# Routed experts: slot table summed on TensorE, gathers with direct indices, weight quantiser in the first part

### What is the reference?

```python
logits = x @ router_w.T                      # (T, 64)
topk_w, topk_ids = top_k(softmax(logits), 8)
topk_w = topk_w / sum(topk_w)
onehot = flat_e[:, None] == arange(64)
pos = cumsum(onehot, axis=0)[arange(N), flat_e] - 1   # place of a token in its expert
valid = pos < 128
idx = where(valid, flat_e * 128 + pos, 64 * 128)
xb = zeros(...).at[idx].set(x[tok])          # gather the rows of each expert
h = silu(xb @ w_gate) * (xb @ w_up)
y = h @ w_down
routed = segment_sum(y[safe] * flat_w * valid, tok)
...
def _weight_quant(w):                        # 256 x 1024, three matrices
    scale = 1.0 / clip(mean(abs(w)), 1e-5)
    return clip(round(w * scale), -1, 1) / scale
```

### What does the change do?

Instead of writing rows to memory, each chunk builds two one-hot operands: `at_slot` (token x place) and `chosen` (token x expert, times token number plus one, and times weight), and TensorE sums their products into a 128 x 128 block, which VectorE adds to `slots` in the chip's memory. The indices come from `slots` by three small operations. The indirect DMAs take columns of `idx_all` as they are, without copies, and GpSimd's expert loop is unrolled. The quantiser's steps are part of the first woven part. Weight loads are issued at other points.

```diff
+        def load_matrix(n):
+            if n:
+                sp.wait_ge(*seen_by("quant", n - 1)[2]("q"))
+            sp.dma_start(wtmp[:], ins["w_bit"][:, n * KD * INNER:(n + 1) * KD * INNER]).then_inc(w_loaded["bit"], 16)
...
+    Q8_AT = [(24.0, 1.0), (44.0, 1.0), (64.0, 1.0)]
...
+        def quantise(n):
+            V.tensor_reduce(wsum[:, col], wtmp[:], AX.X, ALU.add, apply_absolute_value=True).then_inc(*done("sum"))
...
+            V.tensor_scalar(wtmp[:], wtmp[:], wsc[:, col], ROUND, ALU.mult, ALU.add).then_inc(*done("r"))
+            yield 8.5
+            dve.wait_ge(*DVE("r"))
+            V.tensor_scalar(wtmp[:], wtmp[:], ROUND, 1.0, ALU.subtract, ALU.min).then_inc(*done("s"))
+            yield 11.0
+            dve.wait_ge(*DVE("s"))
+            V.tensor_scalar(wq_b[NB_W[n]], wtmp[:], -1.0, None, ALU.max).then_inc(*done("q"))
...
@@ rec_sp
         front_done(sp)
+        for name in ("mlstm", "low"):
+            load_weights(sp, name)
...
@@ moe_pe, end of a chunk
+                pe.wait_ge(*POOL("aw1"))
+                pe.wait_ge(*DVE("B1"))
+                for b in range(BC):
+                    for k in range(TOPK):
+                        last = nc.tensor.matmul(bk[3][:, 0:2 * NE], at_slot[lane][:, b, k, :], chosen[lane][:, b, k, :],
+                                                start=b == 0 and k == 0, stop=b == BC - 1 and k == TOPK - 1)
+                last.then_inc(*done("tab"))
...
@@ moe_pool
-                for b in range(BC):
-                    for k in range(TOPK):
-                        pool.indirect_dma_start(table[:, :], bass.IndirectOffsetOnAxis(ap=slot[lane][:, b, k:k + 1], axis=0),
-                                                rows_w[lane][:, b, k, :], None).then_inc(scattered, 16)
-                pool.wait_ge(scattered, (2 * i + lane + 1) * (16 * BC * TOPK))
-                pool.sem_inc(slots_free, 1)
+                    nc.gpsimd.tensor_tensor(chosen[lane][:, b, :, 0:NE], same[lane][b][:], over(lg1[lane][:, b, :], TOPK), ALU.mult).then_inc(*done(f"at{b}"))
+                    nc.gpsimd.tensor_tensor(chosen[lane][:, b, :, NE:2 * NE], same[lane][b][:], over(gates1[lane][:, b, :], TOPK), ALU.mult).then_inc(*done(f"aw{b}"))
...
-            for u in range(2):
-                nc.gpsimd.tensor_copy(gidx[:, 2 * par + u:2 * par + u + 1], idx_all[:, bass.ds(2 * pair + u, 1)]).then_inc(gidx_set, 1)
-            pool.wait_ge(gidx_set, 2 * pair + 2)
...
-                                        bass.IndirectOffsetOnAxis(ap=gidx[:, 2 * par + u:2 * par + u + 1], axis=0)).then_inc(gathered[par][u], 16)
+                                        bass.IndirectOffsetOnAxis(ap=idx_all[:, 2 * pair + u:2 * pair + u + 1], axis=0)).then_inc(gathered[par][u], 16)
...
-        with pool.Fori(0, NE // RING) as o:
-            for q in QS:
-                pair = o * (RING // 2) + q
...
-                for u in range(2):
-                    nc.gpsimd.tensor_copy(sidx[:, u:u + 1], idx_all[:, bass.ds(2 * pair + u, 1)]).then_inc(sidx_set, 1)
-                pool.wait_ge(sidx_set, 2 * pair + 4)
+        for pair in range(NE // 2):
...
@@ moe_dve
-                    nc.vector.tensor_tensor(same[lane][:], same[lane][:], over(gates1[lane][:, b, :], TOPK), ALU.mult).then_inc(*done(f"ew{b}"))
...
-                    nc.vector.tensor_reduce(weight[lane][:, b, :], same[lane][:], AX.X, ALU.add).then_inc(*done(f"wk{b}"))
...
-                dve.wait_ge(slots_free, c + 1)
...
+                for b in range(BC):
+                    nc.vector.tensor_tensor(same[lane][b][:], over(key[lane][:, b, :], TOPK), wide(mk[lane][:, b, :], NE), ALU.is_equal).then_inc(*done(f"eq{b}"))
+                    yield
+                    nc.vector.tensor_tensor(at_slot[lane][:, b], over(C("turned"), TOPK), wide(place_f[lane][:, b, :], P), ALU.is_equal).then_inc(*done(f"B{b}"))
+                    yield
...
+                nc.vector.tensor_tensor(slots[:].rearrange("p c e -> p (c e)"), bk[3][:, 0:2 * NE], slots[:].rearrange("p c e -> p (c e)"),
+                                        ALU.add).then_inc(*done("tab"))
...
-        quantise_dve()
```

More of the change, by code:

```diff
@@ L315, in own @@
         return tuple(Steps(sem(f"{name}_{engine}_steps")) for engine in ("tensor", "scalar", "vector", "gpsimd"))
-    STREAMS = {st: own(st) for st in ("proj", "attn", "mixed", "spike", "mlstm", "bit", "head", "mqa", "end")}
+    STREAMS = {st: own(st) for st in ("proj", "attn", "mixed", "spike", "quant", "mlstm", "bit", "head", "mqa", "end")}
     def stream(st, pe, act, dve, pool):
@@ L429, in block_program @@
            pool=["b", "e0", "e1", "c0", "c1", "drstd", "rstd"])
-    FRONT = ("proj", "attn", "mixed", "spike")
+    ROUND = 1.5 * 2.0 ** 23
+    KI = INNER // P
+    NB_W = ("wg", "wu", "wd")
+    QAT = 20648
+    wq_b = {n: area(f"q_{n}", [P, KD * INNER], QAT + k * 1024, BF16) for k, n in enumerate(NB_W)}
+    wtmp = area("wtmp", [P, KD * INNER], QAT + 3072)
+    wsum = area("wsum", [P, 3], QAT + 5120)
+    wsc = area("wsc", [P, 3], QAT + 5123)
+    winv = area("winv", [P, 3], QAT + 5126)
+    half_g, half_gu = area("half_g", [P, 1], QAT + 5129), area("half_gu", [P, 1], QAT + 5130)
+    id_b = area("id_b", [P, P], QAT + 5136, BF16)
+    stream("quant", pe=["sum"], act=[], dve=["sum", "mean", "sc", "inv", "r", "s", "q"], pool=[])
+    Q8_AT = [(24.0, 1.0), (44.0, 1.0), (64.0, 1.0)]
+    FRONT = ("proj", "attn", "mixed", "spike", "quant")
     front_stats = {"proj": (bnst[0], mv[0], veps[0]), "mixed": (bnst[1], mv[1], veps[1]), "spike": (bnst4, mv4, veps4)}
@@ L436, in block_program, with matrices, front_chunks @@
     K_AT = [at + TA + 12.0 for at in A_AT]
-    def front_chunks(a, j, m, k):
+    def matrices(work):
+        for n in range(len(NB_W)):
+            yield from timed(work(n), *Q8_AT[n])
+    def front_chunks(a, j, m, k, q=nothing):
         ones_at = [(at, 1.0) for at in A_AT]
-        woven(chunks(m, ones_at), chunks(k, [(at, 1.0) for at in K_AT]), chunks(a, ones_at), chunks(j, ones_at))
+        woven(chunks(m, ones_at), matrices(q), chunks(k, [(at, 1.0) for at in K_AT]), chunks(a, ones_at), chunks(j, ones_at))
     def front_done(eng):
-        for st in FRONT:
+        for st in FRONT[:-1]:
             for s in STREAMS[st]:
@@ L662, in spiking @@
             last.then_inc(*done("dec"))
-        front_chunks(attend, project, mixed, spiking)
+        def quantise(n):
+            yield 3.4
+            pe.wait_ge(*seen_by("quant", n)[2]("sum"))
+            nc.tensor.matmul(SPX[:, 0:1], ones[:], wsum[:, n:n + 1], start=True, stop=True).then_inc(*own_signals("quant", 0)("sum"))
+        front_chunks(attend, project, mixed, spiking, quantise)
     def scaled_rows(dst, c, done):
@@ L995, in spiking, with quantise @@
             yield from row_stats("spike", c, 61.5, 65.8)
-        front_chunks(attend, project, mixed, spiking)
+        def quantise(n):
+            PE, ACTS, DVE, POOL = seen_by("quant", n)
+            done = own_signals("quant", 2)
+            col = slice(n, n + 1)
+            yield 0.0
+            if n == 0:
+                V.tensor_copy(id_b[:], ident[:])
+            dve.wait_ge(w_loaded["bit"], n * 16 + 16)
+            V.tensor_reduce(wsum[:, col], wtmp[:], AX.X, ALU.add, apply_absolute_value=True).then_inc(*done("sum"))
+            yield 4.6
+            dve.wait_ge(*PE("sum"))
+            V.tensor_scalar(wsum[:, col], SPX[:, 0:1], 1.0 / (D * INNER), 1e-5, ALU.mult, ALU.max).then_inc(*done("mean"))
+            dve.wait_ge(*DVE("mean"))
+            V.reciprocal(wsc[:, col], wsum[:, col]).then_inc(*done("sc"))
+            dve.wait_ge(*DVE("sc"))
+            V.reciprocal(winv[:, col], wsc[:, col]).then_inc(*done("inv"))
+            yield 6.0
+            V.tensor_scalar(wtmp[:], wtmp[:], wsc[:, col], ROUND, ALU.mult, ALU.add).then_inc(*done("r"))
[5 more added lines that the diff above has]
+            V.tensor_scalar(wq_b[NB_W[n]], wtmp[:], -1.0, None, ALU.max).then_inc(*done("q"))
+        front_chunks(attend, project, mixed, spiking, quantise)
     RW = weights["rec"]
@@ L1270, in block_program @@
     key = [area(f"key{n}", [P, BC, NE], M0 + 768 + n * MOE_LANE) for n in range(2)]
-    same = [area(f"same{n}", [P, TOPK, NE], M0 + 896 + n * MOE_LANE) for n in range(2)]
+    same = [[area(f"same{n}{b}", [P, TOPK, NE], at) for b, at in enumerate(places)]
+            for n, places in enumerate(((EX0 + 2048, EX0 + 2560), (M0 + 896, M0 + 896 + MOE_LANE)))]
     pickb = [area(f"pickb{n}", [P, BC, NE], M0 + 1408 + n * MOE_LANE, BF16) for n in range(2)]
-    weight = [area(f"weight{n}", [P, BC, TOPK], EX0 + 3200 + 16 * n) for n in range(2)]
     seen = area("seen", [P, NE], M0 + 1472, BF16)
@@ L1278, in block_program @@
     mk = [area(f"mk{n}", [P, BC, TOPK], M0 + 1526 + n * MOE_LANE) for n in range(2)]
-    spill = [area(f"spill{n}", [P, BC, TOPK], M0 + 1542 + n * MOE_LANE) for n in range(2)]
-    slot = [area(f"slot{n}", [P, BC, TOPK], M0 + 1558 + n * MOE_LANE).bitcast(I32) for n in range(2)]
```

(89 more changed lines are left out.)

117 lines of the change are left out of this document (33 added, 84 removed).

### What does the profiler show before the change?

How to read it: one execution, slowest core, us unless ns; L and a number is a source line. 1 busy time by engine, 2 the same in 40 slices (tenths; PEclk the granted TensorE clock), 3 DMA queues, 4 the chain that set the end, 5 groups by cost and what they waited for, 6 DMA issues and landing times.

```text
span 2324.6 us, 35324 instructions
## 1 busy us (share of the span) xinstructions
PE 1762.6 (76%) x11966; PEld 1312.4 (56%) x12056; DVE 1026.1 (44%) x2787; ACT 705.2 (30%) x2204; POOL 607.5 (26%) x711
## 2 busy tenths in 40 slices
PE   6999999996568999534126777335788888988988
PEld 4777777764456665323114554223567677767866
DVE  2455555553431111644501111235577766766532
ACT  2433333342232111311002222111344344433454
POOL 1222212221000000266756666401122112221111
PEclk9999999997789999766659888755899998999999
DMA  4000000001020000103027777430000000000001
GB/s 187 5 6 1 6 6 6 1 1 38 27 91 0 0 0 0 72 10 91 1 46 202 193 192 205 107 137 16 5 16 13 14 16 8 10 8 3 4 1 36
DMA packets 83289, 103.54 MB, mean 45 GB/s; under 512 B 25824, under 2 KB 71776, under 8 KB 82400
## 3 DMA queue, kind: packets, MB, share of 16 engines
q1 hardware_dynamic: 66320, 84.44, 11.4%
q0 software_dynamic: 16864, 17.71, 4.4%
HBM read 84.56 MB, written 17.76 MB: 44 GB/s over the span
## 4 chain that ended last, share of the span: by engine, by line
PE 54%; DVE 14%; issue 9%; DMA 9%; POOL 7%; ACT 5%; SPq 0%; ACTq 0%; POOLq 0%; DVEq 0%; another core or an unknown queue 0%
PE bank L522 4%; POOL slot_table L1537 4%; DMA space<-normalised_rows,gather_rows 4%; PE bank L1091 3%; PE bank L1084 3%; PE bank L515 3%; PE bank L2134 3%; DMA routed_sum<-space,scatter_rows 2%; PE bank L2041 2%; PE bank L2087 2%; PE bank L1077 2%; PE bank L530 2%; PE bank L630 2%; PE bank L2096 1%; PE bank L604 1%
## 5 line engine op out<-in xcount | busy, mean ns | idle before, releaser
L1537 POOL DMA_INDIRECT slot_table<-space x128 | 132.6, 1036 | 90.7 <-issue 39.2
L2339 POOL TENSOR_TENSOR space<-space 128x512 f32<-128x512 f32 x64 | 66.5, 1040 | 324.1 <-DVE space L2605 324.1
L2265 ACT ACTIVATE space<-space 128x128 f32<-128x128 f32 x256 | 99.3, 390 | 113.5 <-DVE space L2601 113.4
L782 POOL TENSOR_TENSOR space<-space 128x512 f32<-128x512 f32 x64 | 66.2, 1039 | 227.8 <-DVE space L885 227.5
L702 ACT ACTIVATE space<-bank,space 128x128 f32<-128x128 f32 x256 | 90.0, 379 | 93.4 <-DVE space L879 93.4
L1590 POOL DMA_INDIRECT routed_sum<-space,scatter_rows x64 | 102.7, 1604 | 49.3 <-ACT space L1519 21.6
L1442 PE MATMUL bank<-ident,space 128*128 128x128 f32 x132 | 27.5, 313 | 106.3 <-DMA space<-normalised_rows,gather_rows 106.2
L1221 DVE TENSOR_TENSOR space<-space 128x32 f32 (+1 forms) x127 | 24.4, 192 | 188.4 <-ACT space L1157 188.4
L1084 PEld LDWEIGHTS bank<-space,w_even 128*64 128x64 f32 x2048 | 70.0, 137 | 54.1 <-DVE space L1221 54.1
L1721 DVE TENSOR_TENSOR space<-space,bank 128x192 f32<-128x192 f32 x64 | 22.7, 355 | 161.4 <-ACT space L1510 161.4
L1458 PE MATMUL bank<-space 128*128 128x384 f32 x256 | 91.8, 503 | 0.7 <-ACT space L1502 0.7
(11 more groups left out here) (389 smaller groups left out, 4407.6 us busy)
## 6 DMA issues: line engine op xcount, KB each, us to landing
space<-in_w_gate_up SPq DMA_DIRECT2D x32, 768.0 KB, 4.9
space<-in_w_down SPq DMA_DIRECT2D x32, 256.0 KB, 5.2
ctxT<-in_ctxT SPq DMA_DIRECT2D x24, 256.0 KB, 2.8
w_even<-in_w_mqa SPq DMA_DIRECT2D x1, 5380.0 KB, 17.7
routed_sum<-zrow SPq DMA_DIRECT2D x2, 2176.0 KB, 11.7
space<-in_w_down SPq DMA_DIRECT2D x32, 128.0 KB, 5.5
space<-routed_sum SPq DMA_DIRECT2D x16, 256.0 KB, 3.4
w_odd<-in_w_spike SPq DMA_DIRECT2D x1, 3253.0 KB, 18.8
```

What stands on the lines that cost most here:

```text
L1537: pool.indirect_dma_start(table[:, :], bass.IndirectOffsetOnAxis(ap=slot[lane][:, b, k:k + 1], axis=0), rows_w[lane][:, b, k, :], None).th ...
L2265: last = nc.scalar.activation(prob4[:, t % 4, j, :], masked[:, t % 2, j, :], ACT.Exp, bias=sm4[:, 0, t % 4, j:j + 1], accum_out=sm4[:, 1, ...
```

### What were the times without the change?

| what | value |
|---|---|
| time, median of 3 | 2328.34 us |
| time of the profiled execution | 2326.61 us |
| its span | 2324.6 us |
| PE busy | 1762.6 us (76%) |
| DVE busy | 1026.1 us (44%) |
| ACT busy | 705.2 us (30%) |
| POOL busy | 607.5 us (26%) |
| PE busy in the first part, 0 to 530 us | 485.11 of 530 us |
| PE, DVE, POOL busy in 960 to 1140 us (routing) | 66.27, 86.18, 100.15 of 180 us |
| PE, DVE, POOL busy in 1210 to 1450 us (experts) | 181.74, 45.04, 160.62 of 240 us |
| granted clock in those three stretches | 0.98, 0.64, 0.89 |
| DMA share in those three stretches | 0.07, 0.19, 0.77 |

### What was predicted before the run?

The prediction took routing to be bound by GpSimd's small indirect writes and the waits for them to land, not by TensorE. Its terms summed as 2328 - 55 - 18 + 7 = 2262 us, range 2236 to 2286.

### Did it help?

The kernel now needs 3.0% more time.

| | before | after |
|---|---|---|
| time, median | 2328.99 us (2325.02 to 2484.35, 4 runs) | 2398.98 us (2392.56 to 2403.12, 4 runs) |
| ratio | | 1.0304, 95% interval 1.0272 to 1.0336: slower |
| span of the profiled execution | 2324.6 us | 2390.6 us |
| PE busy | 1762.6 us | 1951.0 us |
| granted clock, mean | 0.872 | 0.823 |

The kernel became 3% slower, where 3% faster had been forecast. Of the 23 timed executions of the kernel before, 7 took 2483.56 to 2492.61 us, those with a recorded mean clock at 0.799 to 0.802; every ratio leaves them out, while a median of times given beside its number of runs includes them.

What follows compares the result with a forecast made beforehand.

Steps and rivals of the forecast that it cites:

- two weight loads ahead of the recurrence's context: Recurrence: two weight loads issued ahead of its context cost about 4 us; no other cost was named there.
- worst case: Routing pair 57 us at half clock, GpSimd stalling on unrolled code, quantiser costing its full 19 us: 2345 us; slower 0.02.
- 175 instead of 230 gives 55 us: Routing to first gather: four pairs of about 43 us make 172, plus about 3 for index arithmetic and gather issue.
- The step of 33 us a pair without scatters: Routing: first transposes of the first and second pairs of chunks start 33.13 us apart, before any scatter holds them back.
- The 32 one-hot products: Routing, each pair: 32 matmuls of 128 columns behind the shared expert's last ones, 0.27 us each, about 8.5 us.
- The expert loop without index copies: Expert loop: two index copies and an issue go, 1.1 us and some loop overhead over some 14 laps, about 18 us.
- The quantiser in the first part: First part: 19 us of VectorE work, hidden behind scatters before, costs about 3 us where TensorE is busy 485 of 530.

### Why was the prediction wrong?

**The main cause.** The kernel got 70 us slower because the recurrence ahead of routing, whose code is unchanged, ran at the half clock of TensorE (granted 0.50, that is 1.2 GHz) instead of the full one: from its first step to routing it took 402.6 us instead of 251.2, +151.4 us. That the clock is the reason is seen with either kernel. With 24 filler matmuls ahead of the loop and nothing else touched, the changed kernel took 2247.03 us (four executions), 3.2% less than the kernel before, and the traced one ran the loop at 1.00. With TensorE left idle for some 9.8 us at the same place, the kernel before lost the clock inside that gap, ran the loop at 0.50 and took 2483.48 us (one execution).

**The step that failed: the recurrence was given no cost but the 4 us of "two weight loads ahead of the recurrence's context".** As a wait the loads cost 2.8 us, less than the 4 forecast (TensorE waited 6.45 us instead of 3.69 in the first pair of chunks of the input part). But these two loads of weights for later layers, put alone into the kernel before, took it to 2494.42 us, 7% up, in all four executions. In the traced one the pairs of the input part repeated every 30.7 us instead of 27.3, with a granted clock of 0.72 instead of 0.87, the last group of its matmuls began at the half clock, and the loop fell back to it after its first step and stayed there. The kernel after did the same: the full clock had returned near 736.4, some 7 us before it was lost again in the second step, while in the kernel before it had been held without a break from about 702, well ahead of the loop at 718.29. The prediction took the recurrence as a block that only moves in time. It had seen that TensorE's clock varies (0.64 in routing), and named the half clock as a danger in routing only, so that even its worst case was 2345 us.

**What stays open.** The loads are enough, but taking them away is no sure cure: with them moved behind the context, three of four executions of the changed kernel were still at 2386 to 2398 us, and one at 2228.44. The quantiser's work alone, in the first part of the kernel before, left four of five executions at 2330.77 to 2341.68 us, too short for a loop at the half clock. And the kernel before itself came to 2484 to 2493 us in 7 of 23 executions. None of those has a trace, but their time and mean clock (0.799 to 0.802) are about those of the kernel before with the loads (0.798 to 0.801), so it very likely stood near the same edge already, and the change made the bad side the usual one. Which of its other parts add to that, if any, was not settled. Nor was it shown why a loop whose PE is busy for 340.00 of 340 us at the half clock isn't given the full one, while the same loop keeps it with PE busy for 180.57 of 185.

**Routing: the scatters go and a pair of chunks becomes about 43 us, "175 instead of 230 gives 55 us".** The mechanism was right and the size short: routing to the first gather went from 230.0 to 153.4 us, a gain of 76.5. A pair took 40.2 us at first, and 37.0 and 35.6 the next two. The step of 33 us a pair without scatters had been taken from the first pair before, which starts at the half clock (16 records of router matmuls in 3.67 us there, in 2.00 us in the next pair). The 32 one-hot products take 7.15 us where 8.5 were forecast.

**The expert loop without index copies, "about 18 us".** Right in kind; the stage got 26.5 us shorter, and 25.0 us where the kernels before and after were compared with the dense matmuls ahead of the loop in both. A gather now follows a scatter after 0.30 us of issue. How much of the surplus is the unrolled program and how much the copies was not taken apart.

**The quantiser in the first part, "about 3 us".** The first part got 8.0 us longer, and 9.6 with the quantiser's work alone added to the kernel before. The prediction named no path for this work, and overlooked that the three matrices share one place: the chain of waits of the first 110 us goes from the last conversion of one to the load of the next and on to its sum (the second matrix was loaded for 4.77 us from 49.57). The third, in the kernel after:

```profile
64.56 5.12 DMA space<-in_w_bit
69.70 2.29 DVE space L1036
```

The sum of a matrix can only start when its load has landed, and the load only when the matrix before it is done. The same step of VectorE on the chain (adding to x) comes at 80.50 us before and at 88.68 us after, so the whole loss is there by then.

**The sum.** Without the recurrence the terms were 55 + 18 - 3 forecast and 76.5 + 26.5 - 8.0 measured. With the dense matmuls ahead of the loop in both kernels the change is worth 85.2 us (2332.20 against 2247.03), where 66 had been forecast. That the changed kernel with them lies inside the forecast range of 2236 to 2286 us doesn't save the forecast, which was for the kernel without them. The range had no room for a recurrence that changes its clock, and a slower outcome had been given 2 chances in 100.

### What carries over to other kernels?

Where a long serial loop keeps TensorE's clock up with fillers, treat its clock as a state that can be lost at its entry, and read the granted clock of that stage in every trace, also when the change lies elsewhere. A few microseconds more of waiting in an unchanged stage ahead of such a loop (2.8 here) can cost some 150 inside it. Enter the loop behind a dense stretch of matmuls (5.35 us here): none of the ten executions of the two kernels with it was near the time of a loop at the half clock, where 7 of 23 and 4 of 4 were without it. And a transfer put ahead of another on a queue belongs to the price of a change, even if its own data are wanted much later.

### What the hardware did that was not expected

- At the half clock the fillers worked against their purpose: three took 1.39 us of each step (743.38 to 744.77), and the step 2.82 us (743.38 to 746.20) instead of some 1.62 (two in 3.23 us in the kernel before, 904.28 to 907.51). They were on the path and the clock did not rise.
- Both rhythms of the input part are stable to some 0.03 us from pair to pair: 27.3 us in the kernel before, 30.7 us after and with the loads alone.
- GpSimd's products of 128x512 took 2724 ns for the first of each two and 1217 ns for the second, in routing, where VectorE works beside it; in another stage of this kernel products of this shape take it 1039 ns. Spans on this engine are rough in a profile. None of these products is on the chain of waits in routing.
